# Attention and router between two expert stages: two token tiles at a time through all engines

### What does this kernel compute?

```python
x = x + _L0_ffn_ref(_layernorm(x), ...)       # y summed over 6 choices of each token, plus a shared expert
x = x + _L1_xattn_ref(_layernorm(x), ctx, mask)
x = x + _L1_ffn_ref(_layernorm(x), ...)

def _L1_xattn_ref(h, mem, mask):               # 4 batches x 256 tokens, 256 context rows each
    scores = jnp.where(mask[:, None, :], jnp.einsum('bsd,bmd->bsm', h, mem) * scale, -1e30)
    readout = jnp.einsum('bsm,bmd->bsd', softmax(scores), mem)
    return jnp.where(any(mask)[:, None, None], readout, 0)

def _L1_ffn_ref(x, ...):
    shared = silu(x @ shared_gate_w) * (x @ shared_up_w) @ shared_down_w
    logits = x @ router_w                      # 8 experts
    top_val, top_idx = top_k(logits, 2)
    # each expert gets x times sigmoid(top_val) of its tokens; outputs are summed with shared
```

### What does the change do?

All work from the sums of the expert rows to the second logits goes by pairs of tiles, interleaved in the programs of PE, ACT and DVE. ACT norms both tiles of a pair, so GpSimd makes two shifts for a pair. One PSUM bank holds a pair's turned tiles, one its scores, one its turned weights and one its readout, where there were two banks of each by single tiles; each is copied or read for a pair. The last half's low part of the turned tiles is made by GpSimd, and the ranks of the second half of tokens are taken before the second half of the shared expert's products, whose first part now waits for GpSimd's.

```diff
--- before.py
+++ after.py
@@ -354,8 +354,11 @@
         x_shared = sem("x_shared")
         h_even, h_odd, h_turned, hi_done, lo_done = (sem(n) for n in ("h_even", "h_odd", "h_turned", "hT_hi", "hT_lo"))
+        lo_last = sem("hT_lo_last")
         SPLIT = {0: 0, 1: 2 * C, 3: 4 * C}
-        WHOLE_T = {1: 0, 2: 2 * C, 3: 4 * C}
+        WHOLE_T = {1: 0, 2: 2 * C, 3: 2 * C + NP}
+        TURNED = {2: 4, 3: 4 + NP}
+        SHIFTED = {0: 0, 1: NP, 2: 2 * NP, 3: 4 * NP}
         st_done, mv_done, ve_done, rs_done, sh_done = (sem(f"{n}_done") for n in ("st", "mv", "ve", "rs", "sh"))
         hT_done = sem("hT_done")
@@ -429,7 +432,15 @@
             return g.pack0 + min(i, g.PACKS - 1)
-        SUM_BANK = [2, 3, 5, 7]
+        SUM_BANK = [6, 7, 6, 7]
+        TURN_BANK = {2: 4, 3: 5}
+        SCORE_BANK, WEIGHT_BANK, READ_BANK, LOGITS_BANK = 0, 2, 1, 3
+        def logits_place(h):
+            return ps[:, LOGITS_BANK, TH * NE1 * h:TH * NE1 * h + TH * NE1]
         CODES_DONE, ROWS_DONE, OFFS = 3 * len(TABLES), 2, 4
@@ -579,9 +590,9 @@
                 pool.wait_ge(ve_done, NP * k + p + 1)
                 pool.tensor_tensor(rstd[:, r], veps[:, r], neghalf[:, :], ALU.pow).then_inc(rs_done, 1)
                 pool.wait_ge(rs_done, NP * k + p + 1)
-                t = 2 * p + 1
-                pool.tensor_scalar(shift[:, t:t + 1], meanvar[:, t, 0:1], rstd[:, t:t + 1], -1.0,
-                                   ALU.mult, ALU.mult).then_inc(sh_done, 1)
+                for t in ((2 * p + 1,) if k < 2 else (2 * p, 2 * p + 1)):
+                    pool.tensor_scalar(shift[:, t:t + 1], meanvar[:, t, 0:1], rstd[:, t:t + 1], -1.0,
+                                       ALU.mult, ALU.mult).then_inc(sh_done, 1)
             def split_act(j, g, b, s, h, read):
@@ -639,9 +650,14 @@
                 for p in range(NP):
                     inverse_std(k, p)
+            for c in range(C):
+                pool.wait_ge(hi_done, SPLIT[3] + 2 + c + 1)
+                pool.tensor_tensor(hT_lo[:, c, half(1)], hT[:, c, half(1)], hT_hi[:, c, half(1)].bitcast(F32),
+                                   ALU.subtract).then_inc(lo_last, 1)
             for h in range(2, 4):
                 pool.wait_ge(hn_stored[h], 16)
-            pool.wait_ge(h_turned, 8)
+            pool.wait_ge(h_turned, TURNED[3] + NP)
             pool.wait_ge(rows_done, ROWS_DONE + 2)
             packs_in_and_out(second_moe)
@@ -664,9 +680,20 @@
             def norm_odd(k, p):
                 t = 2 * p + 1
-                a.wait_ge(sh_done, NP * k + p + 1)
+                a.wait_ge(sh_done, SHIFTED[k] + p + 1)
                 a.activation(hn[:, t, :], x[:, t, :], ACT.Identity, bias=shift[:, t:t + 1],
                              scale=rstd[:, t:t + 1]).then_inc(h_odd, 1)
+            def norm_pair(k, p):
+                for t, done in ((2 * p, h_even), (2 * p + 1, h_odd)):
+                    a.wait_ge(sh_done, SHIFTED[k] + t + 1)
+                    a.activation(hn[:, t, :], x[:, t, :], ACT.Identity, bias=shift[:, t:t + 1],
+                                 scale=rstd[:, t:t + 1]).then_inc(done, 1)
+            def turned_pair(k, p):
+                a.wait_ge(h_turned, TURNED[k] + p + 1)
+                a.activation(hT[:, :, 2 * P * p:2 * P * p + 2 * P],
+                             ps[:, TURN_BANK[k], :].rearrange("p (c q) -> p c q", c=C), ACT.Copy).then_inc(hT_done, 1)
             def turned_hi(k, h):
                 a.wait_ge(h_turned, 2 * k + h + 1)
@@ -685,7 +712,7 @@
             def rounded(k, h):
                 for c in range(C):
-                    a.wait_ge(hT_done, WHOLE_T[k] + 2 * h + c + 1)
+                    a.wait_ge(hT_done, WHOLE_T[k] + 2 * h + (c + 1 if k == 1 else 2))
                     a.activation(hT_hi[:, c, half(h)], hT[:, c, half(h)], ACT.Copy).then_inc(hi_done, 1)
             def silu(j, g, b, src, fresh=False):
@@ -845,44 +872,54 @@
                      .then_inc(diag_done, 1)
             a.activation(warm[:, :], neghalf[:, :], ACT.Exp)
...
+            def exps(p):
+                for t in (2 * p, 2 * p + 1):
+                    a.wait_ge(sc_done, t + 1)
+                    a.activation(ex[:, t, :], negsc[:, t, :], ACT.Exp, bias=negmax[:, t:t + 1], scale=-1.0,
+                                 accum_out=esum[:, t:t + 1]).then_inc(e_done, 1)
+            def exps_across(p):
+                a.wait_ge(eT_done, 2 * p + 2)
+                a.activation(exT[:, 2 * p:2 * p + 2, :, :],
+                             ps[:, WEIGHT_BANK, :].rearrange("p (t c q) -> p t c q", t=2, c=FC), ACT.Copy)                 .then_inc(eT_copied, 2)
             def logits_out(h):
                 r = slice(TH * h, TH * h + TH)
-                got = y_bank(1, h)[:, 0:TH * NE1].rearrange("p (t e) -> p t e", e=NE1)
+                got = logits_place(h).rearrange("p (t e) -> p t e", e=NE1)
                 a.wait_ge(logits_done, 2 + h + 1)
                 a.activation(cand1[:, r, 0:NE1], got, ACT.Copy).then_inc(scores_done, 1)
                 a.activation(sig1[:, r, :], got, ACT.Sigmoid).then_inc(sig_done, 1)
+            norm_pair(2, 0)
+            turned_pair(2, 0)
+            norm_pair(2, 1)
+            exps(0)
+            turned_pair(2, 1)
+            exps_across(0)
+            norm_pair(2, 2)
+            exps(1)
+            turned_pair(2, 2)
+            exps_across(1)
+            norm_pair(2, 3)
+            round_gate_up(1, 0, 0, False)
+            exps(2)
+            turned_pair(2, 3)
+            exps_across(2)
+            norm_pair(3, 0)
+            turned_pair(3, 0)
+            norm_pair(3, 1)
+            exps(3)
+            exps_across(3)
+            turned_pair(3, 1)
+            rounded(3, 0)
             logits_out(0)
-            norm_odd(3, 3)
-            turned_both(3, 1)
+            norm_pair(3, 2)
+            turned_pair(3, 2)
+            norm_pair(3, 3)
+            turned_pair(3, 3)
             logits_out(1)
+            rounded(3, 1)
             silu_gate(2, 0, 0, fresh=True)
             silu_gate(2, 1, 0, fresh=True)
             for n in range(len(TABLES1)):
@@ -1330,50 +1367,28 @@
                 v.tensor_tensor(x[:, 2 * p:2 * p + 2, :], x[:, 2 * p:2 * p + 2, :],
                                 ps[:, SUM_BANK[p], :].rearrange("p (t d) -> p t d", d=D), ALU.add).then_inc(x_new[2], 1)
...
+            def scores_of(p):
+                v.wait_ge(s_done, 2 * p + 2)
+                for t in (2 * p, 2 * p + 1):
+                    at = M * (t % 2)
+                    v.tensor_tensor_reduce(out=negsc[:, t, :], in0=ps[:, SCORE_BANK, at:at + M], in1=mask_big[:, p, :],
                                            scale=-float(D) ** -0.5, scalar=3e38, op0=ALU.add, op1=ALU.min,
...
+                                           accum_out=negmax[:, t:t + 1]).then_inc(sc_done, 1)
+            def read_out(p):
+                two = slice(2 * p, 2 * p + 2)
+                v.wait_ge(e_done, 2 * p + 2)
+                v.reciprocal(erec[:, two], esum[:, two]).then_inc(rec_done, 1)
+                v.wait_ge(rec_done, p + 1)
+                v.tensor_scalar(escale[:, two], erec[:, two], valid[:, p:p + 1], None, ALU.mult).then_inc(escale_done, 1)
+                v.wait_ge(escale_done, p + 1)
+                v.wait_ge(pv_done, 2 * p + 2)
+                for t in (2 * p, 2 * p + 1):
+                    at = D * (t % 2)
+                    v.scalar_tensor_tensor(x[:, t, :], ps[:, READ_BANK, at:at + D], escale[:, t:t + 1], x[:, t, :],
                                            ALU.mult, ALU.add).then_inc(x_new[3], 1)
...
+                moments(3, p)
             def route1(h):
@@ -1476,15 +1491,31 @@
                 v.wait_ge(y1_part, p + 1)
                 v.tensor_tensor(x[:, two, :], x[:, two, :], y1_in[:, two, 1, :], ALU.add).then_inc(x_new[4], 1)
+            combine(0)
+            moments(2, 0)
+            combine(1)
+            moments(2, 1)
+            scores_of(0)
+            combine(2)
+            moments(2, 2)
+            scores_of(1)
+            combine(3)
+            moments(2, 3)
+            scores_of(2)
+            read_out(0)
+            rest_gate_up(1, 0, 0)
+            read_out(1)
+            scores_of(3)
+            read_out(2)
+            read_out(3)
+            turned_lo(3, 0)
             v.wait_ge(tables_ready, 15)
             route1(0)
-            norm_even(3, 3)
             prob_parts(0)
-            turned_lo(3, 1)
-            times_up_shared1(0)
             route1(1)
             v.wait_ge(count_done, 2)
             v.tensor_copy(cnt_row1[:, :], ps[0:NE1, 3, 0:1].to_broadcast([NE1, P])).then_inc(cnt_done, 1)
+            times_up_shared1(0)
             prob_parts(1)
             place(second_moe)
             fills(second_moe)
@@ -1536,11 +1567,21 @@
                     if t % 2 == 1:
                         mm.then_inc(y_turned[k], 1)
+            def turn_pair(k, p):
+                pe.wait_ge(hT_done, WHOLE_T[k] + p)
```

(100 more changed lines are left out.)

### What does the profiler show before the change?

The page is one execution under the profiler, slowest core; times in us unless marked ns, Lnnn a source line. Parts: engine busy times, 40 slices in busy tenths (PEclk is TensorE's granted clock), DMA queues, the critical chain, the costliest instruction groups (busy, mean ns, idle before and its releaser), DMA issues.

```text
span 372.0 us, 6255 instructions
## 1 busy us (share of the span) xinstructions
PE 313.3 (84%) x1582; PEld 251.5 (68%) x1582; DVE 249.0 (67%) x804; ACT 166.4 (45%) x426; POOL 171.3 (46%) x205
## 2 busy tenths in 40 slices
PE   7898988889999999998799999348699785999920
PEld 6686777777777888887588687236578564887800
DVE  4899784779545556655377787627848688576625
ACT  3645544453055666665444334631257611565300
POOL 4356763200377665447777657503204105746540
PEclk9999999899699999999999999959989969899985
DMA  7998001099948222213222225698591101322237
GB/s 215 409 426 352 1 12 47 0 318 321 273 126 278 88 83 86 73 48 111 99 100 101 85 86 179 220 385 334 214 338 71 57 2 53 103 73 81 77 121 288
DMA packets 24466, 58.90 MB, mean 158 GB/s; under 512 B 3057, under 2 KB 16497, under 8 KB 23153
## 3 DMA queue, kind: packets, MB, share of 16 engines
q1 hardware_dynamic: 18288, 41.72, 31.6%
q0 software_dynamic: 6144, 16.79, 13.6%
HBM read 38.58 MB, written 11.53 MB: 135 GB/s over the span
## 4 chain that ended last, share of the span: by engine, by line
PE 59%; DVE 16%; POOL 6%; DMA 6%; ACT 5%; issue 5%; ACTq 0%; DVEq 0%; POOLq 0%; SPq 0%
PE ps L1773 22%; PE ps L1788 10%; PE ps L1764 3%; DMA y_in<-ye_dram 3%; PE ps L1781 3%; PE ps L1519 3%; POOL ye_dram L620 2%; PE ps L1520 2%; PE ps L1521 2%; PE ps L1634 2%; PE ps L1834 2%; PE ps L1739 2%; POOL act_lo L591 2%; PE ps L1851 2%; PE ps L1870 2%
## 5 line engine op out<-in xcount | busy, mean ns | idle before, releaser
L1773 PE MATMUL ps<-wx,xs 128*128 x408 | 107.5, 386 | 3.6 <-ACT xs L801 2.3
L613 POOL DMA_INDIRECT xg<-hn_dram,row_from x64 | 61.3, 958 | 71.6 <-DVE row_from L1134 26.2
L1773 PEld LDWEIGHTS ps<-wx,xs 128*128 128x128 f32 x408 | 73.2, 193 | 13.9 <-issue 6.4
L620 POOL DMA_INDIRECT ye_dram<-y_pack,row_to x64 | 62.9, 982 | 38.8 <-DVE y_pack L1267 26.9
L1788 PE MATMUL ps<-wx,actT_e 128*128 x204 | 62.0, 386 | 0.0
L1246 DVE COPY actT_e<-ps 128x128 f32<-128x128 f32 x102 | 29.6, 290 | 43.6 <-PE ps L1781 42.9
L1267 DVE SCALAR_TENSOR_TENSOR y_pack<-ps,in_item,y_pack 128x256 f32 x102 | 49.2, 483 | 12.7 <-issue 7.5
L801 ACT ACTIVATE xs<-xgT 128x256 f32 x102 | 42.2, 414 | 13.6 <-issue 3.9
L793 ACT ACTIVATE xgT<-ps 128x256 f32<-128x256 f32 x64 | 24.5, 383 | 48.7 <-PE ps L1764 48.1
L809 ACT ACTIVATE sil_e<-ps 128x128 f32<-128x128 f32 x102 | 28.2, 276 | 37.7 <-PE ps L1773 37.5
L1788 PEld LDWEIGHTS ps<-wx,actT_e 128*128 128x128 f32 x204 | 30.7, 191 | 8.0 <-issue 0.7
(11 more groups left out here) (223 smaller groups left out, 549.0 us busy)
## 6 DMA issues: line engine op xcount, KB each, us to landing
wx<-wx_dram SPq DMA_DIRECT2D x10, 1536.0 KB, 12.6
y_in<-ye_dram SPq DMA_DIRECT2D x4, 1536.0 KB, 11.5
y_pack<-zeros SPq DMA_DIRECT2D x1, 3584.0 KB, 15.6
hn_dram<-hn SPq DMA_DIRECT2D x4, 512.0 KB, 2.8
y_pack<-zeros SPq DMA_DIRECT2D x1, 2048.0 KB, 12.7
y_in<-ye_dram SPq DMA_DIRECT2D x4, 512.0 KB, 5.2
y_pack<-zeros SPq DMA_DIRECT2D x1, 1536.0 KB, 8.7
w_raw<-w_dram SPq DMA_DIRECT2D x3, 384.0 KB, 7.9
```

The source lines that it names most:

```text
L613: pool.indirect_dma_start(out=xg[:, n % NG, :], out_offset=None, in_=hn_dram, in_offset=bass.IndirectOffsetOnAxis(ap=g.row_from[:, c:c + 1 ...
L620: pool.indirect_dma_start(out=g.rows, out_offset=bass.IndirectOffsetOnAxis(ap=g.row_to[:, c:c + 1], axis=0), in_=g.y_pack[:, D * c:D * c + ...
L1773: mm = pe.matmul(ps[:, 2 + n % 2, 0:2 * P], xs[:, n % 2, P * c:P * c + P], g.wx[:, bass.ds(at + 2 * P * c, 2 * P)], start=(c == 0), stop=( ...
```

### What were the times without the change?

| what | value |
|---|---|
| time, median of 3 runs | 373.61 us (373.23 to 373.81) |
| the profiled execution's own time | 373.73 us |
| its span in the profile | 372.0 us |
| mean granted clock of TensorE | 0.938 |
| busy: PE, DVE, ACT, POOL | 313.3, 249.0, 166.4, 171.3 us |
| chain that ended last, by engine | PE 59%, DVE 16%, POOL 6%, DMA 6%, ACT 5%, issue 5% |
| first products with the loaded expert rows begin | 247.34 us |
| first matmul of the second MoE's items (turning gathered rows) | 314.24 us |

### What was expected?

VectorE was expected to pace the paired stage, with the last moments 4 us earlier and part given back, leaving about 2.2 us: 373.6 - 2.2 = 371.4 us, range 368.8 to 373.6 in 8 of 10 cases.

### What happened to the run time?

New time over old: 1.0204, so slower.

| | before | changed |
|---|---|---|
| median time | 373.61 us (5 runs, 372.75 to 374.54) | 381.42 us (5 runs, 378.65 to 383.0) |
| ratio | | 1.0204, 95% interval 1.0167 to 1.0240 |
| profiled execution, its span | 373.73, 372.0 us | 378.65, 376.9 us |
| mean granted clock | 0.938 | 0.918 |

The account below looks back on a forecast made before the run.

Parts of the forecast that it names:

- By pairs, VectorE should pace.: Expert sums to last moments: VectorE's 27.3 us plus waits of 1.5 and about 3 set the end, 4 us earlier.
- About 3 us of wait at the last pair, behind two norms.: Before the last moments: the last pair's exponentials stand behind two norms on ScalarE, a wait of about 3 us.
- The last logits 2 us earlier.: After the last moments: ScalarE's norms, separate turns and table load give part back; last logits at about 293.5, against 295.5.
- GpSimd's subtractions cost nothing: Behind the last logits: GpSimd's two subtractions, about 1.49 us each, end before the shared activation and cost nothing.
- the ranks come earlier: Second routing: ranks no longer wait behind the shared product; their count row comes at about 296, against 300.31.
- The shared activation: After the ranks, ahead of second probabilities, tables and twelve split matmuls: at 297.7 as before, leaving about 2.2 us gain.
- The way to slower: Pair loop: single banks make serial semaphores, over a microsecond more per pair, moments near 290.5, 375.0 us; slower had 0.14.

### Why was the prediction wrong?

It forecast 371.4 us, 2.2 less; measured were 381.4, 7.8 more, outside the range and on the other side.

**The main cause.** In two places of the interleaved programs calls stand where they hold up work that other engines wait for. On ScalarE the norms of the third pair stand behind the first logits' copy, table load and sigmoid, so they start at 292.13 though their inputs were ready at 286.11. On TensorE the third and the fourth pair's sums of expert rows, 2.59 us each, stand ahead of the turning that the next scores need. With both places put right, and all else of the change kept, the kernel took 0.9966 (0.9941 to 0.9992) of the time before, against 1.0204 (1.0167 to 1.0240) with the change as made. With the norms alone moved it took 0.9998 (0.9951 to 1.0046), with the sums alone 1.0097 (1.0055 to 1.0139), so the norms' place is the larger of the two.

**"By pairs, VectorE should pace."** This is the step that failed. The forecast added up 27.3 us of VectorE's work after its first moments and 4.5 us of waits, and had the last moments at 38.2 us from the first product (285.5 less 247.34). They came at 45.1; before the change at 42.4. From its first moments to its last VectorE was busy for 24.1 us and idle for 14.2: the work was put 3.2 us too high and the waits 9.7 us too low. What paced was a serial loop of 7.3 to 7.4 us from one pair's scores to the next. In the second of its three rounds it is nearly all TensorE in its program's order: 1.99 us of scores, 1.73 of readout, 2.59 of a sum, 0.45 of turning, then 0.61 of ScalarE's copy. TensorE's work per pair was read off the trace for no term of the forecast's sum, although the kernel before had shown it as the engine that is busy 13.50 of 13.50 us. With the two sums moved out of the loop, two rounds took 5.3 and 5.9 us and the last moments came at 42.6. The third round stayed at 7.3 us: TensorE waits 2.21 us in it until VectorE has emptied the one readout bank. No run removes that wait.

**"About 3 us of wait at the last pair, behind two norms."** The place was right. With the last pair's exponentials moved ahead of a copy and two norms, on top of the two moves above, the last moments came at 41.8 instead of 43.5, 1.7 us earlier.

**"The last logits 2 us earlier."** The forecast gave 8.0 us from the last moments to the last logits, against 6.0 before, and counted the table load among the reasons. It took 9.3. The forecast had no term for TensorE's clock: TensorE waited 2.37 us for those norms, and its granted clock fell from 1.00 to 0.50 and stayed there for some 13 us. With that wait filled by idle products the stretch took 7.1 us at a clock of 1.00, 2.2 less, and with the norms moved 5.7. All three kernels with this wait had the low clock in the stretch (0.55 to 0.69); of four without it three had 1.00 and one 0.75. The second MoE's items behind it took 42.8 us against 41.9, but that isn't shown to come from this wait: they took 42.9 with it filled and 41.5 in a kernel that kept it.

**"GpSimd's subtractions cost nothing", "the ranks come earlier".** They were not the loss. The way from the last logits to the row table took 11.8 us, 0.9 less than before, and the two subtractions 2.5 us. The shared activation, put at 50.4 us from the first product, came at 57.8, late as the logits before it. With everything behind the last logits put back as it was, the kernel took 1.0163 (1.0111 to 1.0215) of the time before, which can't be told from the 1.0204 of the change as made.

**The way to slower** was named as a serial loop of semaphores, made by single banks, that costs over a microsecond in each pair; it had the last moments at 43.2 us from the first product (290.5 less 247.34) and 375.0 us for the kernel. The loop was there and the moments came at 45.1. A single bank holds up one of its three rounds, TensorE's program order the other two. The norms behind the table load and the clock came on top.

**What stays open.** The trace holds 4.9 of the 7.8 us, since the profiled execution was the fastest of five. The rest has no trace. Moving the norms won 2% of the kernel, over 7 us, where the stretch that it bears on shows 3.6; one profile of each can't say where the rest is. The spread between executions goes with the granted clock in the main (the stretch up to the last moments took 45.1 us at 0.91 in the profile of the changed kernel and 47.0 at 0.86 in that of the kernel with the norms moved, with TensorE's program the same), but what chooses it wasn't tried. The wait for the single readout bank wasn't taken out. Nor was the stretch at the end explained, 16.5 us against 15.9.

### What carries over to other kernels?

When a stage is interleaved by hand, write the loop of one step as a chain through each engine's program order and add up the durations on it, with the wait for each buffer that exists only once; an engine's total work isn't a bound when a ready instruction stands behind others. An operation with a long head, such as a table load, belongs behind everything that another engine already waits for. Where a reorder opens a wait of two microseconds on TensorE, price the work behind it at both clock levels.

### What was unexpected of the hardware?

- A wait of 2.4 us on TensorE was followed by about 13 us at 0.50 of the clock, 1.2 GHz, though TensorE was busy for nearly all of it (11.67 of 11.84 us in the stage to the table). In the kernel before, the same part ran at 0.50 from about 299 to 305.5 us.
- A wait of one length can be followed by the low clock in one profile and not in the next. TensorE's wait of 1.99 us ahead of the first turning was, in all four kernels that have it: the first scores took 3.3 to 3.8 us, against 1.97 in the three kernels without it. Its wait of 2.21 us ahead of the second pair's readout was followed by it in three of seven, where that readout took 2.6 to 3.2 us and not 1.97.
- TensorE's program up to the last moments took 45.1 to 47.0 us in the profiles of the four kernels that share it, with the clock at 0.91 to 0.86.
